# Attention scores as three products of rounded parts, with the softmax sums divided out in the output projection

### What does this kernel compute?

```python
q = rope(rmsnorm(x @ Wq.T)); k = rope(rmsnorm(x @ Wk.T)); v = x @ Wv.T
k_all = concat([k_cache[block_table], k]); v_all = concat([v_cache[block_table], v])   # 512 + 32 keys
scores = einsum('bqhd,bkhd->bhqk', q, k_all) / sqrt(128)
scores = where(valid, scores, -1e30)
probs = softmax(scores, axis=-1)
o = einsum('bhqk,bkhd->bqhd', probs, v_all)
y = einsum('bse,de->bsd', o, Wo)            # 32 sequences of 32 tokens, 32 heads, 8 key heads, D = 128
```

### What was edited?

Keys and queries are split in a rounded part (ScalarE, type fp32r) and a remainder (VectorE for keys, GpSimd for queries), and the scores are three products of the parts. The exponential is one step ahead instead of two. The probabilities are no longer multiplied by the inverse sums: these are collected over a group, transposed by TensorE, inverted by VectorE, stored in memory, loaded back as rows broadcast to all partitions, and multiplied with a head's outputs before the output projection splits them.

```diff
             def scores(n, slot, hk):
...
-                mm(st[:, FIRST:512], q_sb[slot][:, hk, :], keys[:, 0:NPP // 2 + 1], start=True, stop=True)
-                last = mm(st[:, 512:FIRST + LK], q_sb[slot][:, hk, :], keys[:, NPP // 2 + 1:], start=True, stop=True)
+                for to, high, low in ((st[:, FIRST:512], k_hi[:, 0:half * PSIZE], k_lo[:, 0:half]),
+                                      (st[:, 512:FIRST + LK], k_hi[:, half * PSIZE:LK], k_lo[:, half:])):
+                    mm(to, q_hi, high, start=True, stop=False)
+                    mm(to, q_lo, high, start=False, stop=False)
+                    last = mm(to, q_hi, low, start=False, stop=True)
                 last.then_inc(scores_done, 1)
             def p_transpose(i, n):
-                pe.wait_ge(p_ready, i + 1)
+                pe.wait_ge(exp_done, i + 1)
...
+                        if hka % (HK // 2) == 0:
+                            pe.wait_ge(query_lo_done, (g * BG + ja) * 2 + (hka // (HK // 2) + 1))
+                        pe.wait_ge(key_lo_done, i + 3)
                         pe.wait_ge(masked_max, i + 1)
...
+            def key_high(m, n, landed=None, first=False):                       # ScalarE
...
+                nc.scalar.activation(key_hi[n % RING][:, :].rearrange("p (c k) -> p c k", k=PSIZE),
+                                     k_sb[slot][:, :, hk * PSIZE:(hk + 1) * PSIZE], ACT.Copy).then_inc(key_hi_done, 1)
+            def split_ahead(g, n, final=False):
...
+                if hk in (3, 4) and not (final and j == BG - 1):
+                    query_high(ja % 2, hk - 3, group * (2 * DMA) + (ja // 2 + 1) * DMA if hk == 3 else None)
+                landed = (group * (2 * K_DMA) + (ja // 2 + 1) * K_DMA) if hk == HK - 3 else None
+                key_high(g * STEPS + (n + 3), n + 3, landed, isinstance(g, int) and g == 0 and n + 3 < RING)
             def attention_group(g, s):
                 for n in range(STEPS):
                     pt_out(g * STEPS + n, n)
-                    exponential(g * STEPS + (n + 2), n + 2)
+                    exponential(g * STEPS + (n + 1), n + 1, s if n + 1 < STEPS else 1 - s)
+                    split_ahead(g, n)
...
-            def head_split(h, s, landed, free=None):
-                act.wait_ge(head_in[s], landed)
+            def head_split(h, s, free=None):
+                act.wait_ge(head_scaled, h + 1)
...
+            def query_low(b, slot):                                             # GpSimd, twice a sequence
...
+                    nc.gpsimd.tensor_tensor(query_lo[:, slot, part_of, :], q_sb[slot][:, part_of, :], query_hi[slot][:, part_of, :],
+                                            ALU.subtract).then_inc(query_lo_done, 1)
...
-            def normalise(i, n):                                                # VectorE
...
+            def key_low(m, n):
...
+                dve.wait_ge(key_hi_done, m + 1)
+                nc.vector.tensor_tensor(key_lo[:, slot, :, keys], k_sb[slot][:, :, keys],
+                                        key_hi[n % RING][:, :].rearrange("p (c k) -> p c k", k=PSIZE), ALU.subtract)\
+                    .then_inc(key_lo_done, 1)
+            def scale_head(h, s, landed):
+                dve.wait_ge(head_in[s], landed)
+                nc.vector.tensor_tensor(o_raw[s], o_raw[s], scale_raw[s], ALU.mult).then_inc(head_scaled, 1)
...
                     pt_part(i, n, first and n < 2)
-                    if n + 1 < STEPS or not final:
-                        normalise(i + 1, n + 1)
                     if n + 2 < STEPS or not final:
...
                         mask_max(i + 2, n + 2, ja % 2, first and n + 2 < RING)
+                    if n + 3 < STEPS or not final:
+                        key_low(i + 3, n + 3)
...
                     ot_out(i, j, hk, s)
...
-            for h in range(2):
-                last_low(h, h)
-            with dve.Fori(1, HQ // 2) as h:
+            dve.wait_ge(last_in, 4 * DMA)
+            scale_last(0)
+            scale_last(1)
+            last_low(0, 0)
+            last_low(1, 1)
+            scale_head(2, 0, 6 * DMA)
+            with dve.Fori(1, HQ // 2 - 1) as h:
                 for s in range(2):
+                    scale_head(h * 2 + (s + 1), 1 - s, h * (3 * DMA) + (3 + 3 * s) * DMA)
+                    scale_last(h * 2 + s)
                     head_low(h * 2 + s, s)
                     last_low(h * 2 + s, s)
...
+            def load_scale(queue, h, s):
+                of = (inverse_dram[h:h + 1, 0:G - 1, :] if isinstance(h, int) else inverse_dram[bass.ds(h, 1), 0:G - 1, :])
+                queue.dma_start(scale_raw[s], of.rearrange("o g t -> o (g t)").to_broadcast([P, (G - 1) * P])).then_inc(head_in[s], DMA)
...
             def load_head(h, s):                                                # SyncE
                 sp.wait_ge(head_lo, h - 1)
...
                 sp.dma_start(wo_raw[s], wo_of).then_inc(head_in[s], DMA)
+                load_scale(sp, h, s)
...
+            sp.wait_ge(inverse_stored, (G + 1) * (BG * DMA))
+            for quarter in range(4):
+                heads_of = slice(quarter * HQ // 4, (quarter + 1) * HQ // 4)
+                sp.dma_start(last_scale[:, heads_of, :],
+                             inverse_dram[heads_of, G - 1, :].unsqueeze(0).to_broadcast([P, HQ // 4, P])).then_inc(last_in, DMA)
```

More of the change, by code:

```diff
@@ L63 @@
 LORA_SCALING = 32 / LR
+STEPS = BG * HK
 THETA, EPS = 10000.0, 1e-6
@@ L103, in build @@
         o_dram = dram("o_dram", (G, P, HQ, P))
+        inverse_dram = dram("inverse_dram", (HQ, G, P))
         ps = [ctx.enter_context(nc.psum_tensor(f"ps{i}", [P, 1024], F32)) for i in range(4)]
@@ L157, in build @@
         wo_raw = [a[:, (G - 1) * P:HEAD_RAW] for a in head_raw]
+        scale_raw = [arena[:, 8960 + s * (G - 1) * P:8960 + (s + 1) * (G - 1) * P] for s in range(2)]
+        last_scale = arena[:, 10752:10752 + HQ * P].rearrange("p (h t) -> p h t", h=HQ)
+        inverse_t = arena[0:STEPS, 15360:15360 + P]
+        key_hi = [part(f"key_hi{i}", 10752 + i * LK, [P, LK]) for i in range(RING)]
+        query_hi = [part(f"query_hi{s}", 10752 + RING * LK + s * NQ_BLK * P, [P, NQ_BLK, P]) for s in range(2)]
         y_hi, y_lo = part("y_hi", 8192, [P, KC, T]), part("y_lo", 12288, [P, KC, T])
@@ L198, in build @@
         vn_sb = [wstage[:, i * HK * D:(i + 1) * HK * D] for i in range(2)]
+        q_at = nc.sbuf_base
         q_all = sb("q_all", [P, 2 * NQ_BLK * P])
+        query_lo = nc.alloc_sbuf_tensor_at("query_lo", [P, 2, NQ_BLK, P], F32R, offset=q_at)
         q_sb = [q_all[:, i * NQ_BLK * P:(i + 1) * NQ_BLK * P].rearrange("p (n t) -> p n t", n=NQ_BLK) for i in range(2)]
@@ L215, in build @@
         negmax = sb("negmax", [P, RING])
-        rowsum = sb("rowsum", [P, RING])
+        rowsum = sb("rowsum", [P, 2 * STEPS])
         ot_sb = sb("ot_sb", [P, HQ, P])
@@ L274, in build @@
         v_in = [sem(f"v_in{s}") for s in range(2)]
-        mask_ready, scores_done, masked_max, exp_done, sum_inverse, p_ready, pt_done, pt_dve, pt_act, pv_done, ot_ready, y1_done, y1_ready = map(
-            sem, ("mask_ready", "scores_done", "masked_max", "exp_done", "sum_inverse", "p_ready", "pt_done", "pt_dve", "pt_act",
+        query_hi_done, query_lo_done, key_hi_done, key_lo_done = map(
+            sem, ("query_hi_done", "query_lo_done", "key_hi_done", "key_lo_done"))
+        q_in = [sem(f"q_in{s}") for s in range(2)]
+        sums_turned, inverse_ready, inverse_stored, last_in, head_scaled, last_scaled = map(
+            sem, ("sums_turned", "inverse_ready", "inverse_stored", "last_in", "head_scaled", "last_scaled"))
+        mask_ready, scores_done, masked_max, exp_done, pt_done, pt_dve, pt_act, pv_done, ot_ready, y1_done, y1_ready = map(
+            sem, ("mask_ready", "scores_done", "masked_max", "exp_done", "pt_done", "pt_dve", "pt_act",
                   "pv_done", "ot_ready", "y1_done", "y1_ready"))
@@ L292, in build @@
         ROPE_BLK = NQ_BLK + NK_BLK
-        STEPS = BG * HK
+        K_DMA = (NPP + 1) * DMA
         def load_diag(queue, engine, first, last, landed):
@@ L590, in gather_values @@
                         .then_inc(gathered_in[slot], DMA)
+            def query_low(b, slot):
+                for half in range(2):
+                    pool.wait_ge(query_hi_done, b * 2 + (half + 1))
+                    part_of = slice(half * NQ_BLK // 2, (half + 1) * NQ_BLK // 2)
+                    nc.gpsimd.tensor_tensor(query_lo[:, slot, part_of, :], q_sb[slot][:, part_of, :], query_hi[slot][:, part_of, :],
+                                            ALU.subtract).then_inc(query_lo_done, 1)
             v_rows = v_pages.rearrange("g t n -> (g t) n")
+            query_low(0, 0)
+            query_low(1, 1)
             pool.wait_ge(value_rows_ready, 1)
@@ L773, in _, with exponential @@
             rope_out(ROPE_BLK * G - 1, 1, ROPE_BLK * G // 2 - 1)
-            def exponential(i, n):
+            def exponential(i, n, parity):
```

(138 more changed lines are left out.)

13 lines of the change are left out of this document (10 added, 3 removed).

### What did one profiled run look like?

The page is one execution under the profiler, slowest core; times in us unless marked ns, Lnnn a source line. Parts: engine busy times, 40 slices in busy tenths (PEclk is TensorE's granted clock), DMA queues, the critical chain, the costliest instruction groups (busy, mean ns, idle before and its releaser), DMA issues.

```text
span 1656.7 us, 32336 instructions
## 1 busy us (share of the span) xinstructions
PE 1544.6 (93%) x8710; PEld 1248.1 (75%) x8711; DVE 1137.0 (69%) x2485; ACT 754.0 (46%) x2298; POOL 425.0 (26%) x471
## 2 busy tenths in 40 slices
PE   4999999978999999979999989999999999999998
PEld 3566666646777777768888878888788887878886
DVE  2667767776488888867777767777777767443354
ACT  2135656642456555544444444444444444323331
POOL 3012222226266666622221221222122211010000
PEclk9899999998999999989999999999999999999999
DMA  6324675337443456437877876787778786434421
GB/s 203 146 71 157 215 257 200 101 121 240 140 128 96 127 155 198 142 111 230 274 252 251 280 227 237 232 282 231 272 241 280 232 288 198 148 109 135 136 73 51
DMA packets 208829, 309.27 MB, mean 187 GB/s; under 512 B 19827, under 2 KB 159635, under 8 KB 204004
## 3 DMA queue, kind: packets, MB, share of 16 engines
q1 hardware_dynamic: 173284, 193.00, 36.7%
q0 software_dynamic: 24528, 84.78, 15.7%
q10 hardware_dynamic: 10928, 30.54, 4.7%
HBM read 249.79 MB, written 58.46 MB: 186 GB/s over the span
## 4 chain that ended last, share of the span: by engine, by line
PE 84%; issue 5%; DVE 4%; ACT 3%; DMA 2%; SPq 1%; POOL 1%; ACTq 0%; DVEq 0%; POOLq 0%
PE ps L1086 15%; PE ps L1068 7%; PE ps L1077 7%; PE ps L1069 7%; PE ps L915 5%; PE ps L1013 4%; PE ps L1015 4%; PE ps L1014 4%; PE ps L1122 4%; PE ps L1123 4%; PE ps L1124 4%; PE ps L1088 3%; PE ps L939 2%; PE ps L941 2%; PE ps L940 2%
## 5 line engine op out<-in xcount | busy, mean ns | idle before, releaser
L779 ACT ACTIVATE p_all<-p_all,negmax 128x544 f32<-128x544 f32 x256 | 191.7, 749 | 347.6 <-DVE negmax L1526 347.5
L1086 PEld LDWEIGHTS ps<-stage,cache 128*128 128x128 f32 x2048 | 251.2, 193 | 74.5 <-DVE stage L1543 27.6
L1086 PE MATMUL ps<-stage,cache 128*128 128x128 f32 x2048 | 278.7, 279 | 26.1 <-issue 15.9
L1526 DVE CUSTOM_DVE_ANT_0 p_all<-ps,mask_all 128x544 f32<-128x544 f32 x256 | 185.2, 723 | 29.2 <-DVE mask_all L1517 8.9
L1068 PE MATMUL ps<-cache,q_all 128*128 128x288 f32 x512 | 169.2, 412 | 0.7 <-ACT stage L745 0.7
L1013 PE MATMUL ps<-w_hi,x_hi 128*128 128x512 f32 x384 | 158.6, 413 | 6.1 <-DVE x_lo L1453 5.1
L1077 PE MATMUL ps<-ident,p_all 128*128 128x128 f32 x1024 | 154.7, 274 | 2.5 <-DVE p_all L1534 2.5
L1379 DVE TENSOR_TENSOR w_lo<-cache,w_hi 128x1024 fp32r<-128x1024 f32 x94 | 114.6, 1220 | 59.5 <-ACT w_hi L640 57.7
L1069 PE MATMUL ps<-cache,q_all 128*128 128x256 f32 x512 | 153.8, 382 | 0.0
L1543 DVE COPY stage<-ps 128x256 f32<-128x256 f32 x256 | 108.3, 423 | 66.1 <-PE ps L1078 58.1
L1015 PE MATMUL ps<-w_hi,x_lo 128*128 128x512 f32 x384 | 151.1, 393 | 0.0
(11 more groups left out here) (232 smaller groups left out, 3137.6 us busy)
## 6 DMA issues: line engine op xcount, KB each, us to landing
cache<-in_k_pages SPq DMA_DIRECT2D x512, 128.0 KB
cache<-in_experts SPq DMA_DIRECT2D x16, 1536.0 KB, 7.2
rope_dram<-stage SPq DMA_DIRECT2D x80, 256.0 KB, 2.5
q_all<-rope_dram SPq DMA_DIRECT2D x32, 512.0 KB
arena<-o_dram SPq DMA_DIRECT2D x30, 448.0 KB, 3.9
routed_dram<-arena ACTq DMA_DIRECT2D x47, 256.0 KB, 2.0
wstage<-in_wqkv SPq DMA_DIRECT2D x11, 1024.0 KB, 5.4
o_dram<-acc ACTq DMA_DIRECT2D x4, 2048.0 KB, 10.5
```

The costliest lines, as they stand in the source:

```text
L779: nc.scalar.activation(p_sb[n % RING][:, :], p_sb[n % RING][:, :], ACT.Exp, bias=negmax[:, n % RING:n % RING + 1], scale=-1.0, accum_out=r ...
L1086: mm(bank(6)[:, 0:P], v_sb[slot][:, c, hk * D:(hk + 1) * D], pt_sb[n % 2][:, c * P:(c + 1) * P], start=c == 0, stop=False)
L1526: nc.vector.tensor_tensor_reduce(out=p_sb[n % RING][:, :], in0=ps[n % 2][:, FIRST:FIRST + LK], in1=mask[slot][:, :], scale=1.0, scalar=3.0 ...
```

### How long did it take before?

| what | value |
|---|---|
| time, median of 3 runs | 1662.9 us (1659.97 to 1665.94) |
| the profiled execution: time, span | 1658.78 us, 1656.7 us |
| busy share of the span | TensorE 93%, VectorE 69%, ScalarE 46%, GpSimd 26% |
| granted TensorE clock, mean | 0.981 |
| 900 to 1400 us (attention): TensorE busy, of each 100 us | 94.6, 97.9, 95.6, 98.0, 94.4 us |
| matmul instructions in the same stretches (19 a step) | 665, 708, 693, 710, 670 |
| DMA share, 900 to 1400 us | 0.74 to 0.80 |
| 1500 to 1600 us (output projection): TensorE, VectorE, ScalarE busy; DMA share | 100.0, 34.1, 30.4 us; 0.42 |
| exponential (ScalarE, 256 steps) | 749 ns each, and 187 ns to read the sum |
| mask and extreme (VectorE, 256 steps) | 723 ns each, and 83 ns to read the extreme |
| multiplication by the inverse sum (VectorE, 256 steps) | 505 ns each, reciprocal 154 ns |
| copies of transposed probabilities | VectorE 423 ns; ScalarE 368 and 250 ns |
| copy of the step's output (VectorE) | 290 ns |

### Did it help?

Slower: a run takes 10.9% more time than it did.

The kernel after takes 1843.85 us (median of 4 runs, 1839.85 to 1849.15) against 1662.38 us for the kernel before (median of 4 runs): a ratio of 1.1092, with a 95% interval of 1.107 to 1.1114. The profiled execution spans 1838.5 us, 181.8 us more than the one before.

A forecast was written before the change was run, and what follows sets the result against it. The prediction took a loop through the other engines to bound attention, and load, scaling and remainders in a row the output projection: 1663 + 30 (attention) + 105 (heads) + 10 (last inverses) = 1808 us, range 1735 to 1875.

The forecast's parts named there:

- Output projection, steady heads: Output projection: load, scaling and remainders in a row, about 9 us a head against 5.4; about 105 us over 29 heads.
- The last group's inverses: Loading the last group's inverses through memory was to cost about 10 us once.
- The forecast's loop: Attention: ScalarE's copies, exponential, key rounding, then VectorE's remainder, next scores, values, transposes; 5.5 us over two steps, about 2.75 each.
- The query rounding: Attention: ScalarE's query rounding in two steps of eight was to raise the step from 2.75 to 2.83 us.
- The sum for attention: Attention: a step of 2.83 us against a mean of 2.75 us, a loss of perhaps 30 us over 256 steps.
- TensorE's 2.40 us: Attention: six one-pass score products at about 0.72 us instead of about 0.9; TensorE alone would come to 2.40 us a step.
- the forecast's way to a faster kernel: Loads overlap scaling so TensorE bounds the heads, attention runs at 2.40 us a step: about 1620 us; faster given 0.07.

The follow-up runs named there:

- all three waits mended: Kernel after with head h+1 scaled behind head h's remainders, keys rounded four steps ahead with remainder before mask, last inverses from 4096-byte rows: 1678.88 us.

### Why was the prediction right in direction and short in size?

The forecast was 1808 us, slower by about 145 us; measured were 1844 us, slower by 181 us. The main cause is the order of work on VectorE in the output projection. The change scales the outputs of head h+1 ahead of forming the remainders of head h, while the load of h+1 may only start when the remainders of h-1 are done; so load, scaling and remainders run in a row for every head, 8.9 us where TensorE needs 5.4. With the scaling put behind the remainders alone, the time fell from 1844 to 1749 us.

- **Output projection, steady heads: right.** Forecast were 9 us a head and 105 us in all; measured were 8.9 us and, by turning the order, 94 us. The parts came out near what the forecast had for them: the three loads of a head had landed 5.7 us after the first was issued (forecast: 5.6 to 6.1), and the scaling took 1.09 us, as the subtraction of the same width had before.
- **The last group's inverses: the mechanism was right, the size was not.** Forecast were 10 us once, a term for which no row of the kernel before was given. VectorE waited 34.5 us for the four broadcast loads, which moved 2 MB at 71 GB/s. Reading the same bytes from contiguous rows of 4096 bytes instead of 512-byte rows took 22 us off the time and left a wait of 12.3 us, near the forecast's 10. The longer wait makes up 24.5 of the 36 us by which the forecast fell short; attention makes up another 15, the steady heads took 11 less than forecast, and of the other 7 or so, 3 lie ahead of attention and the rest was not traced.
- **Attention: slower as forecast, 45 us instead of 30, and the loop was not quite the one named.** The forecast built a loop of 2.75 us a step (its terms add to 5.4 us for two steps, not the 5.5 it gave, so 2.70) through ScalarE's copies, exponential and key rounding. ScalarE was faster than that sum, since its instructions overlap: the rounding ended 1.8 us after the copy's start, not 2.0. In an undisturbed step, 2.68 us, VectorE went from the mask of the scores of n+2 straight to the key remainder of n+3, and the scores of n+3 waited for that. The forecast's loop, from copy to copy, took 5.34 us for two steps, 2.67 a step. So the two paths meet within some hundredths of a us; the edit that undid the loop moved both, and how much of the 45 us each would hold alone was not tried. With keys rounded a step earlier and the remainder ahead of the mask, attention went from 756.5 to 710.8 us with all the work kept.
- **The query rounding: the size was right by luck.** In two steps of eight ScalarE also rounds queries, and the forecast lengthened both, to a mean of 2.83 us. One step of eight became longer, 3.82 us, and seven stayed at 2.68, which makes 2.82 us. Of the added 1.1 us, 0.43 were VectorE's wait for ScalarE, as forecast; 0.63 came from the key remainder, which took 1.35 us instead of 0.72 beside GpSimd's query remainder and which the forecast had at one size.
- **The sum for attention set an undisturbed step against a mean.** The forecast of 2.83 us was compared with the mean of 2.75 us, which holds pauses that an undisturbed stretch doesn't show; an undisturbed step before took 2.59 us. By its own figures the difference of 0.08 us gives 20 us over 256 steps, not the 30 it put down; undisturbed against undisturbed it is 2.59 to 2.82 us, or 59 us. Measured were 45: over all of attention the mean went from 2.78 us (711.6 / 256) to 2.96 us (756.5 / 256), so less time went into pauses (0.19 us a step before, 0.14 after).
- **TensorE's 2.40 us: wrong.** The forecast took 0.19 us off a step, by 0.72 us for six one-pass products in place of four two-pass ones. The six took 0.84 us where nothing held them up (keys rounded a step earlier, ScalarE's second copy left out). Even that was not gained: from the first score product to the values product it was 0.91 us without the key remainder, 0.92 before. The values product can't start before ScalarE and VectorE have copied the transposed probabilities, and the score products fill that time. With the loop gone the step stopped at 2.57 us; with ScalarE's second copy of 250 ns left out as well it went to 2.45 us, and there TensorE itself had no gap. So the change had next to nothing to win in attention as it stood, and the forecast's way to a faster kernel, 1620 us, was not reached: with all three waits mended and all work kept the kernel took 1679 us, still 0.9% above the kernel before.

### What carries over to other kernels?

VectorE worked its instructions in the order written, head after head. In such an order, an operation that waits for a load, put ahead of the operation that frees the next load's buffer, turns double buffering into a row; write down for each buffer which instruction frees it and what stands in the same queue before that. Before counting on shorter products, look at what the time under them hides: here score products and copies of 0.9 us ran side by side, and with the products alone shorter a step went only from 2.59 to 2.57 us. An undisturbed step must be set against an undisturbed step, and a small broadcast load should be measured before it is called small: here 2 MB held VectorE for 34.5 us.

### What did the runs show of the hardware?

GpSimd held VectorE up. In the kernel after, GpSimd's one addition over 4096 columns ran into the scaling of a head:

```profile
1526.22 8.91 POOL L639 TENSOR_TENSOR cache<-cache 128x4096 f32<-128x4096 f32 x1 [79.87 <-DMA cache<-x_dram]
```

```profile
1529.16 6.91 DVE L1669 TENSOR_TENSOR arena<-arena 128x896 f32<-128x896 f32 x1 [8.42 <-DMA arena<-inverse_dram]
```

The scaling takes 1.09 us elsewhere; here it took 6.91 us and ended 0.94 us after GpSimd did (1535.13 us). The kernel before has the same addition on GpSimd, and beside it a remainder took 5.79 us instead of 0.69, so the stall is not new with the change. In attention a key remainder took 1.35 us instead of 0.72 beside GpSimd's query remainder, in one step of eight (mean over all steps 805 ns). The Trainium skill, "SBUF — State Buffer", section "Who interferes with whom", says that a VectorE instruction with two inputs in SBUF contends with a GpSimd instruction that reads SBUF, and that the lock on the ports they share is exclusive; the trace agrees, 6.91 against 1.09 us.

Four broadcast loads of 512 KB from 512-byte rows moved 2.00 MB in 28 us, 71 GB/s, at a DMA share of 0.61; from contiguous 4096-byte rows the four landed about 7 us after the last issue. The Trainium skill, "DMA: Bandwidth & Descriptors", section "Specifications", puts line rate at transfers of 512 bytes and more. These pieces had 512 bytes and stayed at 71 GB/s, while 286 GB/s came in during the 9 us of the long rows, other loads among them; the measurement decides for this load. The edit changed the length of the pieces and their spacing together, so which of the two matters is not shown.

In the 36 us in which TensorE had almost nothing to do, its mean granted clock was 0.61, between its levels of 1.2 and 2.4 GHz, and in the steady heads, with gaps in every one, 0.88; with the gaps gone (the scaling behind the remainders) it was 0.99.
